# First conv tile in halves, the last tile's products moved forward, the last down product in halves

### What is the reference?

```python
# layer 0, context part: a causal convolution of outer products of the context with itself
kv = jnp.einsum('bhil,bhjl->bijhl', k_, v_)        # k = v = ctx, 32 heads of 8 rows
y = irfft(rfft(kv, 2 * L) * rfft(ssm_kernel, 2 * L))[..., :L] + kv * D
x = x + tanh(g_xattn[0]) * einsum('bijhl,bhil->bjhl', y, layernorm(x))
# layer 0, feed-forward: 8-bit rows, ternary weights, hidden 1408
x = x + tanh(g_ffn[0]) * bit3(silu(bit1(ln(x))) * bit2(ln(x)))
# layer 1, context part: softmax attention on 256 memory rows per batch, masked
x = x + tanh(g_xattn[1]) * softmax(ln(x) @ ctx.T / sqrt(512)) @ ctx
# layer 1, feed-forward: activations rounded in groups of 64, weights sign(w) * mean|w|, hidden 2048
x = x + tanh(g_ffn[1]) * sgn3(silu(sgn1(ln(x))) * sgn2(ln(x)))
```

### What was edited?

The first tile's context and Toeplitz rows are loaded in halves (half of the context blocks, one head of Toeplitz rows), and its pairs, squares and D are done in halves. TensorE begins with the five products that need only the first half of the context and no D; x's transposes for the first tile go to another PSUM bank, and the order of the products is changed. In the attention, context rows are loaded ahead of the tiles of x; the last weights of feed-forward B have homes of their own, and all five remaining signings stand in tile 0 of that phase. At the last tile of feed-forward B the first three silus and products stand between the steps of tile 14's rounding. The last down product is made as two products of 256 columns, each with its own residual and store.

```diff
-        B_HOME = (0, 1, 2, 3, 4, 5, 6, 7, 1, 2, 3, 4, 5, 6, 7, 3, 5, 6, 7, 5, 6, 7, 6, 7)
+        B_HOME = (0, 1, 2, 3, 4, 5, 6, 7, 1, 2, 3, 4, 5, 6, 7, 3, 5, 6, 7, 5, 6, 7, 8, 9)
         B_EARLY = {10: 0, 11: 1, 12: 2, 13: 3, 14: 4}
-        B_FFN = {1: 5, 3: 6, 5: 7, 7: 8, 8: 9, 10: 10, 11: 11, 12: 12}
-        ROWS_FFN = {0: 0, 2: 1, 4: 2, 6: 3, 9: 4, 13: 5}
-        RELOAD_FFN = {11: (0,), 12: (1,), 13: (2,), 14: (3, 4), 15: (5,)}
+        B_FFN = {1: 5, 3: 6, 5: 7, 7: 8, 8: 9, 9: 10, 10: 11, 11: 12, 12: 13, 13: 14}
+        ROWS_FFN = {0: 0, 2: 1, 4: 2, 6: 3, 14: 4}
+        RELOAD_FFN = {11: (0,), 12: (1,), 13: (2,), 14: (3,), 15: (4, 5)}
         NBA = 12
-        SIGN_STEP = {3: 12, 4: 13, 6: 14, 8: 15, 10: 16, 12: 17, 14: 18}
+        SIGN_STEP = {3: 12, 5: 13, 6: 14, 7: 15, 8: 16, 13: 17, 15: 18}
...
-                load_context(0)
-                load_toeplitz(0)
+                sp.dma_start(cx_sb[0][:, 0:NCX // 2], cx[0][:, 0:NCX // 2]).then_inc(s_cfirst, 16)
+                load_first_toeplitz(0, s_tfirst)
+                sp.dma_start(cx_sb[0][:, NCX // 2:NCX], cx[0][:, NCX // 2:NCX]).then_inc(s_cx[0], 16)
                 load_x(0)
+                load_first_toeplitz(1, s_tp[0])
                 load_x(1)
                 load_context(1)
                 load_toeplitz(1)
...
                 reload(6)
                 load_memory(1)
-                reload(7)
-                load_rows(6)
-                load_b(13)
                 store_between(NT - 2)
                 store_between(NT - 1)
+                reload(7)
+                load_memory(2)
+                load_memory(3)
+                load_rows(5)
                 reload(8)
-                load_memory(3)
+                load_rows(6)
+                load_memory(4)
                 reload(9)
+                reload(10)
                 load_rows(7)
-                reload(10)
-                load_memory(4)
-                load_b(14)
+                load_memory(5)
                 reload(11)
                 reload(12)
-                load_memory(5)
+                load_b(15)
+                load_memory(6)
                 reload(13)
                 reload(14)
-                load_b(15)
-                load_memory(6)
+                load_b(16)
+                load_memory(7)
                 reload(15)
-                load_memory(7)
-                for j in range(16, 20):
...
+                load_b(22)
+                load_b(23)
                 load_b(21)
-                load_b(22)
                 fb_turn_x(2)
-                load_b(23)
                 for n in range(NT):
                     if 2 <= n < NT - 1:
                         fb_turn_x(n + 1)
                     for half in range(2):
                         fb_turn_hidden(n, half)
-                sp.wait_ge(g_r, NT)
-                sp.dma_start(out_t[(NT - 1) % B * HALVES + (NT - 1) // B], x_sb[:, NT - 1, :]
-                             ).then_inc(f_st[1], 16)
+                for part_l in range(2):
+                    cols = slice(part_l * L // 2, (part_l + 1) * L // 2)
+                    sp.wait_ge(g_r, NT + part_l)
+                    sp.dma_start(out_t[(NT - 1) % B * HALVES + (NT - 1) // B][:, cols], x_sb[:, NT - 1, cols]
+                                 ).then_inc(f_st[1], 16)
 
             @block.gpsimd
...
                     if n == 0:
-                        last.then_inc(s_kv, 1)
+                        for half in range(2):
+                            off = half * rows // 2
+                            if half == 1:
+                                pool.wait_ge(s_cx[0], 16)
+                            nc.gpsimd.tensor_tensor(at(kv_k, E + off * NP, [[NP, rows // 2], [E, 3], [1, E]]),
+                                                    at(cx_sb[k], off * EX, [[EX, rows // 2], [0, 3], [1, E]]),
+                                                    at(cx_sb[k], off * EX + 1, [[EX, rows // 2], [1, 3], [1, E]]), ALU.mult
+                                                    ).then_inc(s_kv, 1)
                         return
...
                 def first_conv():
+                    pe.wait_ge(s_tfirst, 32)
+                    pe.wait_ge(s_sq, 1)
+                    pe.wait_ge(s_first, 1)
+                    pe.wait_ge(s_kv, 1)
+                    for lo, li in ((3, 0), (3, 1), (2, 0), (2, 1), (1, 0)):
+                        conv_part(0, 0, lo, li)
+                    pe.wait_ge(s_first, 2)
+                    conv_part(0, 0, 0, 0)
+                    conv_part(0, 0, 1, 1)
+                    pe.wait_ge(s_sq, 2)
+                    pe.wait_ge(s_first, 3)
                     pe.wait_ge(s_kv, 2)
-                    pe.wait_ge(s_sq, 1)
-                    pe.wait_ge(s_tfix, 2)
-                    conv_block(0, 0, 3)
-                    conv_block(0, 0, 2)
+                    conv_part(0, 0, 2, 2)
+                    conv_part(0, 0, 3, 2)
+                    last = conv_part(0, 0, 3, 3)
+                    last.then_inc(s_y, 1)
                     turn_q(0)
-                    conv_block(0, 0, 1)
+                    pe.wait_ge(s_first, 4)
+                    conv_block(0, 1, 3)
+                    turn_q(1)
+                    conv_block(0, 1, 2)
                     pe.wait_ge(s_qc, 1)
-                    conv_block(0, 0, 0).then_inc(s_y, 1)
-                    turn_q(1)
-                    conv_block(0, 1, 3)
-                    conv_block(0, 1, 2)
-                    conv_block(0, 1, 1)
+                    conv_block(0, 1, 0)
                     pe.wait_ge(s_qc, 2)
-                    conv_block(0, 1, 0).then_inc(s_y, 1)
+                    conv_block(0, 1, 1).then_inc(s_y, 1)
 
                 def conv(n):
                     if n + 1 < NT:
                         turn_q(n + 1)
...
+                def b_last_down():
+                    k = (NT - 1) % 2
+                    pe.wait_ge(g_r, NT - 2)
+                    pe.wait_ge(g_h, NT * NCB)
+                    for part_l in range(2):
+                        cols = slice(part_l * L // 2, (part_l + 1) * L // 2)
+                        for half in range(2):
+                            if part_l == 0:
+                                pe.wait_ge(h_T[k][half], 32 * (NT // 2))
+                            for c in range(half * JB // 2, (half + 1) * JB // 2):
+                                for part in range(2):
+                                    last = nc.tensor.matmul(bank(6 + k if part_l == 0 else 0)[:, 0:L // 2], fb_hT[k][:, part, c, :], b_wT[2][:, c, cols],
+                                                            start=(c == 0 and part == 0), stop=(c == JB - 1 and part == 1))
+                        last.then_inc(g_dn, 1)
 
                 def b_down(n):
...
-                for n in range(NT - 4, NT):
+                for n in range(NT - 4, NT - 1):
                     b_down(n)
+                b_last_down()
 
...
-                    src = bank(4 if n == 1 else 0)
+                    src = bank(4 + n if n < 2 else 0)
...
+                def square_first(half):
+                    act.wait_ge(s_cx[0] if half else s_cfirst, 16)
+                    rows = LB * G * B // 2
+                    kv_0 = kv[0].rearrange("p l g c -> p (l g c)")
+                    nc.scalar.activation(at(kv_0, half * rows * NP, [[NP, rows], [1, E]]),
+                                         at(cx_sb[0], half * rows * EX, [[EX, rows], [1, E]]), ACT.Square).then_inc(s_sq, 1)
...
                     nc.scalar.activation(fb_qp[n % 2][:, 0, :], fb_q[n % 2], ACT.Copy).then_inc(g_hi, 1)
 
                 act.dma_start(d_first[:, :], dskip[0:2 * G].rearrange("(a n) -> a n", a=1).to_broadcast([P, 2 * G])
-                              ).then_inc(s_dfirst, 16)
-                square(0)
+                              ).then_inc(s_tfirst, 16)
+                square_first(0)
+                square_first(1)
                 act.dma_start(kp_sb, taps_in).then_inc(s_kin, 16)
                 act.dma_start(d_sb[:, :], dskip.rearrange("(h a) -> h a", a=1)).then_inc(s_kin, 16)
                 act.dma_start(gates[:, 0:2], g_xattn.rearrange("(a n) -> a n", a=1).to_broadcast([P, 2])
                 act.dma_start(gates[:, 2:4], g_ffn.rearrange("(a n) -> a n", a=1).to_broadcast([P, 2])
                               ).then_inc(s_gate, 16)
                 norm_q(0)
+                copy_q(0)
                 norm_q(1)
-                copy_q(0)
-                act.wait_ge(s_gate, 32)
-                nc.scalar.activation(gates[:, :], gates[:, :], ACT.Tanh).then_inc(s_tanh, 1)
-                act.wait_ge(s_tanh, 1)
-                act.wait_ge(s_const, 6)
                 for n in range(NT):
                     if n == 2:
                         act.wait_ge(s_kpad, 16)
...
                 copy_p(NT - 1)
                 for n in range(NT):
                     for c in range(NCB):
-                        if c > 0 or n not in (1, 2):
```

(182 more changed lines are left out.)

19 lines of the change are left out of this document (6 added, 13 removed).

### What does the profiler show before the change?

The page is one execution under the profiler, slowest core; times in us unless marked ns, Lnnn a source line. Parts: engine busy times, 40 slices in busy tenths (PEclk is TensorE's granted clock), DMA queues, the critical chain, the costliest instruction groups (busy, mean ns, idle before and its releaser), DMA issues.

```text
span 711.6 us, 9462 instructions
## 1 busy us (share of the span) xinstructions
PE 689.8 (97%) x3162; PEld 387.1 (54%) x3162; DVE 589.9 (83%) x1064; ACT 377.8 (53%) x573; POOL 270.6 (38%) x412
## 2 busy tenths in 40 slices
PE   5999999999999999999999999999999999999897
PEld 3777777777544444566654444444444444444343
DVE  3999988999999998747876999888888988889870
ACT  2355975373589898555656644334434433444420
POOL 5578789788756563546500001111110111110000
PEclk9999999999999999999999999999999999999999
DMA  8574374434169779979132233334331253433134
GB/s 290 177 267 134 94 268 134 126 134 119 38 149 196 172 193 191 219 264 369 35 85 75 60 74 89 89 89 89 75 88 45 61 89 89 89 75 75 30 69 110
DMA packets 140288, 90.97 MB, mean 128 GB/s; under 512 B 118992, under 2 KB 118992, under 8 KB 140240
## 3 DMA queue, kind: packets, MB, share of 16 engines
q1 hardware_dynamic: 138512, 86.35, 45.5%
q0 software_dynamic: 1200, 3.93, 1.6%
q10 hardware_dynamic: 528, 0.09, 0.1%
HBM read 53.04 MB, written 8.47 MB: 86 GB/s over the span
## 4 chain that ended last, share of the span: by engine, by line
PE 77%; DVE 10%; ACT 4%; POOL 3%; DMA 3%; issue 3%; SPq 0%; ACTq 0%; POOLq 0%; DVEq 0%
PE psum L814 26%; PE psum L678 17%; PE psum L831 15%; PE psum L741 7%; PE psum L753 4%; PE psum L797 3%; PE psum L775 3%; DMA phase_space<-phase_space 1%; DVE phase_space L1235 1%; DMA phase_space<-in_ctx 1%; DVE ln_bn L277 1%; DMA phase_space<-in_taps 1%; DVE phase_space L1280 1%; PE psum L666 1%; POOL phase_space L528 1%
## 5 line engine op out<-in xcount | busy, mean ns | idle before, releaser
L814 PE MATMUL psum<-phase_space 128*128 128x512 f16 x1024 | 225.8, 381 | 3.4 <-DVE phase_space L1280 3.0
L678 PE MATMUL psum<-phase_space 128*128 128x288 f32 x640 | 163.6, 411 | 8.9 <-DVE phase_space L1320 8.7
L814 PEld LDWEIGHTS psum<-phase_space 128*128 128x128 f16 x1024 | 100.2, 98 | 127.3 <-issue 5.1
L678 PEld LDWEIGHTS psum<-phase_space 128*128 128x128 f32 x640 | 120.3, 192 | 41.0 <-issue 8.6
L653 POOL DMA_DIRECT2D out<-x_sb x15 | 9.3, 621 | 307.0 <-DVE x_sb L1313 307.0
L831 PE MATMUL psum<-phase_space 128*128 128x512 f16 x512 | 112.6, 379 | 0.0
L831 PEld LDWEIGHTS psum<-phase_space 128*128 128x128 f16 x512 | 50.1, 98 | 60.4
L1084 ACT ACTIVATE phase_space<-psum,b_scalars 128x512 f32<-128x512 f32 x64 | 43.2, 681 | 73.8 <-PE psum L814 72.5
L1090 ACT ACTIVATE phase_space<-phase_space,magic 128x1024 f32<-128x1024 f32 x32 | 36.5, 1149 | 85.2 <-DVE phase_space L1292 85.2
L741 PE MATMUL psum<-phase_space 128*128 128x512 bf16 (+1 forms) x384 | 79.0, 361 | 0.5 <-DVE phase_space L1177 0.5
L1280 DVE SCALAR_TENSOR_TENSOR phase_space<-psum,b_scalars,phase_space 128x512 f32<-128x512 f32 x64 | 47.6, 747 | 28.4 <-ACT phase_space L1084 28.4
(11 more groups left out here) (112 smaller groups left out, 992.8 us busy)
## 6 DMA issues: line engine op xcount, KB each, us to landing
phase_space<-in_L_weights SPq DMA_DIRECT2D x24, 512.0 KB, 5.8
phase_space<-in_L_weights SPq DMA_DIRECT2D x12, 704.0 KB, 7.2
phase_space<-kpad SPq DMA_DIRECT2D x14, 512.0 KB, 4.2
phase_space<-in_context_heads SPq DMA_DIRECT2D x16, 384.0 KB, 4.9
x_sb<-in_x_tiles SPq DMA_DIRECT2D x16, 256.0 KB, 4.6
phase_space<-in_context_turned SPq DMA_DIRECT2D x8, 512.0 KB, 6.0
x_between<-x_sb SPq DMA_DIRECT2D x16, 256.0 KB
x_sb<-x_between SPq DMA_DIRECT2D x16, 256.0 KB, 6.6
```

The source lines that it names most:

```text
L678: last = nc.tensor.matmul(at(bank(4 * hh + lo), 0, [[64, B], [1, NP]]), toep[n % 2][:, hh, (lo - li) * P:(lo - li + 1) * P], kv[n % 2][:, ...
L814: last = nc.tensor.matmul(bank(2 * (m % 3) + w), fb_qT[n % 2][:, kk % 2, kk // 2, :], b_wT[w][:, kk // 2, c * 512:(c + 1) * 512], start=(k ...
```

### What were the times without the change?

| what | before |
| --- | --- |
| time, median of 3 runs (lowest to highest) | 711.37 us (709.87 to 712.41) |
| the profiled execution: its own time, its span | 713.35 us, 711.6 us |
| TensorE, VectorE, ScalarE, GpSimd busy | 97%, 83%, 53%, 38% |
| chain that ended last, share of TensorE | 77% |
| longest waits of TensorE: first conv product, for D in the diagonal | 8.7 us |
| up products of feed-forward B, for VectorE's product | 3.0 us in two waits, the longest 2.4 us |
| attention readout, for nothing that is shown, and for a memory | 1.1 and 0.3 us |
| attention scores, for a copy by ScalarE | 0.9 us |
| feed-forward A down product, for a transpose | 0.8 us |

### Faster or slower?

Change in run time: -1.0%.

The kernel with the change took 703.53 us (median of 4 runs, 702.99 to 704.85), the one before beside it 710.69 us (4 runs, 709.87 to 712.41). The ratio is 0.9899, with an interval from 0.9874 to 0.9924: 7.2 us faster (5.4 to 9.0).

The account below looks back on a forecast made before the run. TensorE, busy for 97% of the span, was taken to bound the kernel. Start, last tile, tail and attention loads gave 711.4 - 3.0 - 4.1 - 0.2 - 0.5 = 703.6 us, 8 times in 10 between 701.0 and 706.8.

Parts of the forecast that it names:

- the last tile: Feed-forward B, tile 15: with products moved forward, TensorE's 2.37 us wait and 1.8 us of slow matmuls go, 4.1 us gained.
- slow stretch: Tile 15, behind TensorE's 2.37 us wait: 16 matmuls take 5.31 us against 3.5 in a full stream; expected to go, 1.8 us.
- the three down products that follow: End of feed-forward B: they cover the chain to tile 15's transposes; no size of its own.
- The start: First tile of the convolution: first product at 5.6 us instead of 8.66, a gain of 3.0 us.
- the floor: Kernel start: the semaphore also waits for the D values, whose load takes 4.6 us, so about 5.3 us at the earliest.
- the stream behind just moves forward: Convolution start: second halves should land before TensorE needs them, so the first product's 3.0 us gain carries on.
- The middle: Attention: the new load order can save part of three short waits, 0.5 us gained.
- The tail: After the last product: half a residual saves 0.35 us, half a store perhaps a little, narrow matmuls may cost; 0.2 us gained.
- The way to slower: Narrow matmuls cost as much as wide (+6.9 us), five signings in last phase's tile 0 cost some 4; about 715 us; slower: 0.03.

### Why was the prediction right?

The forecast was 703.6 us, and 703.53 us were measured. That the two lie 0.07 us apart is in part luck: the forecast took 7.8 us off a time before of 711.4 us, and measured were 7.2 us (5.4 to 9.0) against 710.69. Right was the place of the gain; the sizes were off by up to a factor of about three in the small terms, and these errors partly cancel.

**Main cause: the last tile.** The forecast was that moving the first products of tile 15 ahead of tile 14's rounding ends a wait of 2.37 us and a slow stretch behind it, 4.1 us together. This part alone made the kernel 3.8 us faster (ratio 0.9947, 0.9934 to 0.996), about half of the whole 7.2 us. The wait was no shortage of TensorE work: VectorE had put the product that frees the PSUM bank behind 15 operations of tile 14's scaling and rounding, so that it came at 673.11 us, and in the changed trace, where it comes ahead of the rounding, 128 matmuls run through in 27.89 us. The silu that the product needs stood behind ScalarE's rounding steps too, until 671.88 us, so moving the product alone would have left it waiting for that. The forecast also said that the three down products that follow cover the chain to the last transposes; they do, for with this part alone the 128 matmuls of the last four down products ran in one stream.

The step that was too simple is the slow stretch. It was taken from one trace as a fixed 1.8 us. The windows of the profile of the kernel before show what it is; columns: window, us, busy time of TensorE, its weight loads, VectorE, ScalarE and GpSimd, then the granted clock, the DMA share and GB/s.

```profile
673.90:675.60 1.70, 1.68 (x7) 0.74 (x8) 1.37 (x2) 0.69 (x1) 0.00 (x0) 0.89 0.00 0
675.60:679.00 3.40, 3.40 (x10) 1.27 (x9) 0.00 (x0) 0.00 (x0) 0.00 (x0) 0.55 0.00 0
```

The same place in the kernel with only the order of loads, signings and x preparation changed:

```profile
671.50:673.30 1.80, 1.79 (x9) 0.84 (x10) 1.36 (x2) 0.69 (x1) 0.00 (x0) 1.00 0.00 0
673.30:675.20 1.90, 1.90 (x11) 0.83 (x10) 0.00 (x0) 0.03 (x1) 0.00 (x0) 1.00 0.00 0
```

In the first, TensorE's granted clock fell, to a mean of 0.55 in 3.4 us, after it had stood still for 2.37 us and had taken up work again; in the second, after the same wait, it stayed at 1.00. VectorE and ScalarE did nothing in those 3.4 us, so it was not their reading of PSUM that held TensorE up. Weight loads in the slow stretch of the kernel before stand 0.42 to 0.43 us apart:

```profile
675.64 0.15 PEld L814 LDWEIGHTS psum<-phase_space 128*128 128x128 f16 x1 [0.28 <-issue]
676.06 0.15 PEld L814 LDWEIGHTS psum<-phase_space 128*128 128x128 f16 x1 [0.28 <-issue]
676.49 0.15 PEld L814 LDWEIGHTS psum<-phase_space 128*128 128x128 f16 x1 [0.28 <-issue]
```

A full stream has 13.99 us for 64, or 0.22 each, so this is the level of 1.2 GHz and not of 2.4. The Trainium skill, "TensorE: Matmul & The Clock Gate", section "Wait — 56ns, not 53.3ns?", states 426.7 ns from start to start at 512 columns for the lower level; the trace agrees with its 0.42 to 0.43 us. What the wait costs is thus 2.37 us in each of the three traces that have it, and about 1.7 us more (5.31 against 3.63) in two of them. Filling the wait with 11 matmuls whose result isn't used, with nothing else earlier, left the time within its uncertainty (ratio 0.9991, 0.998 to 1.0002), so the slow stretch is worth up to 1.4 us on average (0.2% of 711.88), not 1.8.

How often it comes can be read from the mean granted clock of every run. The stretch lowers that mean by about 0.002 (0.45 of 3.4 us in 711.6), and in the profiled executions the clock fell at no other place before the last product had ended. A mean of 0.998 or less stands at 29 of the 53 runs of the three kernels with the wait (15 of 29, 5 of 12 and 9 of 12), which took about 0.9, 2.4 and 1.7 us longer on average than the others of their kernel; at 2 of the 10 runs with the wait filled; and at none of the 10 runs of the two kernels without the wait (the whole change, and the last tile's part alone). So the slow stretch goes with the wait, and it comes in not much more than half of the executions, for a fall behind the last product, which costs nothing, lowers the mean as well. An estimate from these counts is 29 / 53 * 1.7 = 0.9 us on average; with the wait itself that is 3.3 us, inside the 2.8 to 4.7 measured.

**The start.** The forecast was a first product at 5.6 us and 3.0 us gained, with the D values' load (4.6 us in the trace before) as the floor. The first product came at 6.05 us, and the start's part alone gained 2.5 us (ratio 0.9965, 0.9951 to 0.998). The step that failed is the floor: in the changed kernel the D values landed after 3.3 us, and the half block of Toeplitz rows was the last to arrive, at 1.19 + 4.77 = 5.96 us. Half the bytes came 1.17 us earlier than all of them had (7.13 us); most of the rest of the 2.6 us is the two adds of D, 1.26 us, which no longer stand before the first product. The second part of the forecast, that the stream behind just moves forward, held: TensorE has no further wait there, but its first 20 products took 6.75 us in the trace of the whole change and 7.85 us in that of the start's part alone.

**The middle.** The forecast was 0.5 us for a new order of loads in the attention, as part of three short waits. This part alone, with the x preparation and the signings of feed-forward B, gave 1.6 us (ratio 0.9978, 0.9965 to 0.9992). The term was mis-sized: the readout's waits went altogether, and the scores' from 0.9 to 0.2 us, at the price of a wait for a transpose in feed-forward B that grew from 0.3 to 1.0 us. Whether it gives as much on top of the earlier start stays open: from feed-forward A to tile 3 of feed-forward B the old order took 221.9 us with the early start alone, and the whole change 221.5, one trace each. The three other traces with the old order, all with the late start, took 223.1 to 224.2 us.

**The tail.** The forecast was 0.2 us. By the two traces the last product's end to the end of the span went from 711.6 - 706.87 = 4.73 us to 701.3 - 697.20 = 4.1 us, and the narrow matmuls cost almost nothing more. The last product in the chain of waits (start us, us, what), before:

```profile
699.95 6.92 PE psum L831 x32
```

and after:

```profile
690.20 7.00 PE psum L865 x64
```

So 0.63 - 0.08 = 0.55 us were gained. The tail was not run alone.

**The way to slower** did not come about. A matmul of 256 columns took 0.11 us, half of a wide one, so the narrow products cost 0.08 us and not 6.9; and the five signings in tile 0 of the last phase left no wait of TensorE there.

The parts, each alone, sum to 2.5 + 3.8 + 1.6 = 7.9 us, with the tail 8.4; the whole gave 7.2 (5.4 to 9.0). They add up within what the runs can tell.

### What carries over to other kernels?

Where the bottleneck is busy for 97% of the span, list its few waits with their releasers and ask of each which list of another engine holds the releasing instruction back: here products moved ahead of rounding work that TensorE did not wait for yet were worth about half of the gain. Size a slow stretch after a wait from several traces, since the clock fell after the same wait in one execution and not in another, and look at the mean granted clock of every run to see how often. For the first product, look for the operand that lands last and use products that don't need it or its preparation: half a load came 1.2 us earlier, and a product that needs no diagonal saved as much again.

### What did the runs show of the hardware?

At the start of the program TensorE's products ran at half their later rate while the column of the granted clock said 1.00. The kernel before (columns: window, us, TensorE busy, granted clock, DMA share, GB/s):

```profile
8.66:12.10 3.44, 3.44 (x7) 1.00 1.08 370
12.10:14.50 2.40, 2.40 (x10) 1.00 1.05 427
```

That is 0.49 us each in the first stretch and 0.24 each in the second, while the loads went on at the same DMA share, so the loads alone were not the reason. Its timeline later has 0.25 each:

```profile
16.88 5.02 PE L678 MATMUL psum<-phase_space 128*128 128x288 f32 x20
```

The factor of two is that between TensorE's two levels, 1.2 and 2.4 GHz; that the clock is the reason is likely but not shown, since the column doesn't say it. How long it lasted differs: the first 14 products took 5.80, 5.92, 6.34 and 6.40 us in the four traces with the old start, at the same place and after the same wait. The shortest and the longest:

```profile
8.66 5.80 PE psum L678 x14
8.68 6.40 PE psum L679 x14
```

The Trainium skill, "TensorE: Matmul & The Clock Gate", section "What's actually happening", states that the number of slow matmuls at the start varies from run to run of one kernel; these traces, of four kernels with the same start, fit that, with 5.80 to 6.40 us.

The landing of a small load changed with what was issued beside it: the same 2 KB of D values, issued first on ScalarE's queue in every kernel, landed after 4.5 to 4.6 us in four traces with whole first loads and after 3.3 us in both traces with halves.
